# Loading x and storing the output in pairs of entries in a graph layer on one core

## What was changed

x is loaded two entries at a time, one transfer of 1 MB instead of two of 512 KB, with one semaphore for both; only entries 0 and 1, the first of all, are still loaded one by one. In the first pass the load of a pair of slots is issued when both slots have been read. In the second pass the two entries of a pair are stored in one transfer, after the seventh drain, and loaded in one transfer. The half-entry stores of the last pair stay. The bytes moved, the rows of 4 KB they consist of and the buffers stay as they were.

```diff
--- before.py
+++ after.py
@@ -163,7 +163,8 @@
         w_scaled = sem("w_scaled")
         w_back_turned = sem("w_back_turned")
         w_ready = sem("w_ready")
-        x_loaded = [sem(f"x_loaded{s}") for s in range(16)]
+        x_loaded = [sem(f"x_loaded{s}") if s % 2 == 0 else None for s in range(16)]
+        second_loaded = sem("second_loaded")
         g_loaded = [sem(f"g_loaded{s}") for s in range(NB)]
         dve_step = sem("dve_step")
         pool_step = sem("pool_step")
@@ -218,7 +219,7 @@
         xb_made = sem("xb_made")
         prod_done = sem("prod_done")
         drained = sem("drained")
-        out_stored = [sem(f"out_stored{s}") for s in range(4)]
+        out_stored = [sem(f"out_stored{s}") for s in range(2)]
 
         block = ctx.enter_context(nc.Block())
 
@@ -301,21 +302,26 @@
         @block.sync
         def _(sp):
             def load_x(slot, e):
-                sp.dma_start(x1[slot], x[e, :, :]).then_inc(x_loaded[slot], 16)
+
+                tile = (xring if slot < 8 else region_a)[:, slot % 8:slot % 8 + 2, :]
+                sp.dma_start(tile, x[bass.ds(e, 2), :, :].rearrange("e p n -> p e n")).then_inc(x_loaded[slot], 16)
+
+            def load_first(slot):
+                sp.dma_start(x1[slot], x[slot, :, :]).then_inc(second_loaded if slot else x_loaded[0], 16)
 
             def load_gumbel(i):
                 sp.dma_start(gum[i], gumbel_block[i, :, :]).then_inc(g_loaded[i], 16)
 
 
-            load_x(0, 0)
-            load_x(1, 1)
+            load_first(0)
+            load_first(1)
             sp.dma_start(w_in, adj).then_inc(w_loaded, 16)
-            for s in range(2, 16):
+            for s in range(2, 16, 2):
                 load_x(s, s)
             sp.dma_start(bias_c[:, :], bias.rearrange("(p a) -> p a", a=1)).then_inc(bias_loaded, 16)
             with sp.Fori(1, GROUPS // 4) as it:
-                for s in range(16):
-                    sp.wait_ge(h_made, it * 16 + (s - 15))
+                for s in range(0, 16, 2):
+                    sp.wait_ge(h_made, it * 16 + (s - 14))
                     load_x(s, it * 16 + s)
 
 
@@ -330,39 +336,34 @@
                     sp.wait_ge(h_made, 4 * GROUPS - 15 + s)
                 load_gumbel(i)
 
-            for s in range(4):
-                if s % 2 == 0:
-                    sp.wait_ge(adj_made, sim_upto(3 + s // 2))
+            for s in range(0, 4, 2):
+                sp.wait_ge(adj_made, sim_upto(3 + s // 2))
                 load_x(s, s)
             sp.wait_ge(rrow_done, 2)
             load_x(4, 4)
-            load_x(5, 5)
             sp.wait_ge(tt_hi, 9)
             sp.wait_ge(tt_lo, 9)
             sp.wait_ge(t_made, 2)
             load_x(6, 6)
-            load_x(7, 7)
-
-            def store(p, u, e):
-                sp.wait_ge(drained, 7 * p + (6 + e))
-                slot = 2 * (u % 2) + e
-                sp.dma_start(out[2 * p + e, :, :], gout[:, slot, :]).then_inc(out_stored[slot], 16)
+
+            def store(p, u):
+                sp.wait_ge(drained, 7 * p + 7)
+                slot = 2 * (u % 2)
+                sp.dma_start(out[bass.ds(2 * p, 2), :, :].rearrange("e p n -> p e n"),
+                             gout[:, slot:slot + 2, :]).then_inc(out_stored[slot // 2], 16)
 
             with sp.Fori(0, PAIRS // 4 - 1) as it:
                 for u in range(4):
-                    for e in range(2):
-                        store(it * 4 + u, u, e)
-                    for e in range(2):
-                        load_x(2 * u + e, it * 8 + (2 * u + e + 8))
+                    store(it * 4 + u, u)
+                    load_x(2 * u, it * 8 + (2 * u + 8))
             for u in range(3):
-                for e in range(2):
-                    store(PAIRS - 4 + u, u, e)
+                store(PAIRS - 4 + u, u)
 
             for nth, e, c in ((4, 0, 1), (5, 1, 1), (6, 0, 0), (7, 1, 0)):
                 sp.wait_ge(drained, 7 * (PAIRS - 1) + nth)
-                sp.dma_start(halves(out[B - 2 + e, :, :])[c], halves(gout[:, 2 + e, :])[c]).then_inc(out_stored[2 + e], 16)
-            for s in range(4):
-                sp.wait_ge(out_stored[s], 16 * (PAIRS // 2 + s // 2))
+                sp.dma_start(halves(out[B - 2 + e, :, :])[c], halves(gout[:, 2 + e, :])[c]).then_inc(out_stored[1], 16)
+            for s in range(2):
+                sp.wait_ge(out_stored[s], 16 * (PAIRS // 2 + 3 * s))
 
 
         @block.gpsimd
@@ -511,7 +512,7 @@
 
             def x_and_bias(u, e, nth):
 
-                act.wait_ge(x_loaded[2 * (u % 4) + e], nth * 16 + (LOADS1 + 16))
+                act.wait_ge(x_loaded[2 * (u % 4)], nth * 16 + (LOADS1 + 16))
                 nc.scalar.activation(x_of(u, e), x_of(u, e), ACT.Identity, bias=bias_c[:, 0:1]).then_inc(xb_made, 1)
 
             def high_quarter(k):
@@ -623,7 +624,9 @@
                 last.then_inc(mv_made, 1)
 
             def tile_moments(it, u, k):
-                dve.wait_ge(x_loaded[4 * u + k], it * 16 + 16)
+                if isinstance(it, int) and (it, u, k) == (0, 0, 1):
+                    dve.wait_ge(second_loaded, 16)
+                dve.wait_ge(x_loaded[4 * u + k // 2 * 2], it * 16 + 16)
                 moments(x1[4 * u + k], u % 2, k, stats_made)
 
             def small(ins):
@@ -869,8 +872,7 @@
 
                 if i == 1:
                     dve.wait_ge(xb_made, 2 * p + 2)
-                    dve.wait_ge(out_stored[2 * (u % 2)], 8 * p + ((u % 2) * -8))
-                    dve.wait_ge(out_stored[2 * (u % 2) + 1], 8 * p + ((u % 2) * -8))
+                    dve.wait_ge(out_stored[u % 2], 8 * p + ((u % 2) * -8))
                 dve.wait_ge(prod_done, 7 * p + i)
                 dst = gout[:, 2 * (u % 2) + e, c * HALF:(c + 1) * HALF]
                 nc.vector.scalar_tensor_tensor(out=dst, in0=bank, scalar=w_back[:, 0:1],
```

## What the kernel has to compute

```python
h = jnp.maximum(_layernorm(x, axis=-1), 0.0)
# in the graph layer, with x = h:
xp = jnp.transpose(x, (2, 0, 1))                 # (1024, 64, 128)
x_avg = xp.mean(axis=1)                          # needs every entry
x_norm = x_avg / jnp.maximum(jnp.linalg.norm(x_avg, axis=-1, keepdims=True), 1e-12)
sim = (x_norm @ x_norm.T + 1.0) * 0.5
adj = (sim_flat + gumbel[:, 0] > 1.0 - sim_flat + gumbel[:, 1])
...                                              # common neighbours, W, deg, dinv
Wn = dinv[:, None] * W * dinv[None, :]
xw = jnp.einsum('nbt,to->nbo', xp, weight)
out = jnp.einsum('sd,sbt->dbt', Wn, xw) + bias
# result: x + transpose(out, (1, 2, 0))
```

## The kernel as it stood

| | |
|---|---|
| time, median of 3 runs | 845.06 us (844.61 to 845.88) |
| the profiled execution: its own time | 845.77 us |
| the profiled execution: its span | 843.9 us |
| TensorE (PE) busy | 808.4 us, 96% |
| VectorE (DVE) busy | 601.0 us, 71% |
| ScalarE (ACT) busy | 452.7 us, 54% |
| GpSimd (POOL) busy | 75.1 us, 9% |
| the x, gumbel and output transfers' queue | 109.13 MB, 34.0% of 16 engines' span |

### Its profile

How to read it: one execution, slowest core, us unless ns; L and a number is a source line. 1 busy time by engine, 2 the same in 40 slices (tenths; PEclk the granted TensorE clock), 3 DMA queues, 4 the chain that set the end, 5 groups by cost and what they waited for, 6 DMA issues and landing times.

```text
span 843.9 us, 13485 instructions
## 1 busy us (share of the span) xinstructions
PE 808.4 (96%) x4718; PEld 419.3 (50%) x4718; DVE 601.0 (71%) x917; ACT 452.7 (54%) x514; POOL 75.1 (9%) x97
## 2 busy tenths in 40 slices
PE   2998899999899999999999999999999999999998
PEld 1543364644345555555555555555555555555553
DVE  7999476799766666666666666666666666666663
ACT  3888742654355555555555555555555555555550
POOL 3777710000000000000000000000000000000000
PEclk9999999999999999999999999999999999999999
DMA  9999922013322222222222222222222222222111
GB/s 361 405 396 354 389 89 100 2 50 139 111 100 100 101 100 100 100 99 99 99 99 99 99 99 99 99 99 99 99 99 99 99 99 99 99 102 111 56 56 75
DMA packets 29401, 109.47 MB, mean 130 GB/s; under 512 B 3392, under 2 KB 3520, under 8 KB 28352
## 3 DMA queue, kind: packets, MB, share of 16 engines
q1 hardware_dynamic: 29376, 109.13, 34.0%
HBM read 75.56 MB, written 33.55 MB: 129 GB/s over the span
## 4 chain that ended last, share of the span: by engine, by line
PE 84%; issue 5%; DVE 5%; ACT 3%; POOL 3%; DMA 1%; POOLq 0%; SPq 0%; ACTq 0%; DVEq 0%
PE psum L1162 63%; PE psum L1153 9%; PE psum L1175 4%; PE psum L997 3%; ACT tt L425 1%; POOL rn L394 1%; PE psum L1112 1%; PE psum L979 1%; DMA xring<-in_x_dram 1%; DVE tt L739 1%; PE psum L1066 1%; DVE gout L758 1%; POOL tt L406 0%; DVE region_a L692 0%; PE psum L1038 0%
## 5 line engine op out<-in xcount | busy, mean ns | idle before, releaser
L1162 PE MATMUL psum<-tt,aop 128*128 128x512 f16 x1260 | 280.8, 381 | 3.2 <-DVE gout L876 3.2
L1162 PE MATMUL psum<-tt,region_a 128*128 128x512 f16 x1260 | 279.1, 379 | 0.4 <-DVE gout L876 0.4
L1162 PEld LDWEIGHTS psum<-tt,aop 128*128 128x128 f16 x1260 | 122.3, 98 | 146.9 <-issue 6.1
L1162 PEld LDWEIGHTS psum<-tt,region_a 128*128 128x128 f16 x1260 | 122.1, 98 | 142.6 <-issue 0.9
L885 DVE SCALAR_TENSOR_TENSOR gout<-psum,w_back,gout 128x512 f32<-128x512 f32 x90 | 67.4, 749 | 64.8 <-PE psum L1162 64.8
L876 DVE SCALAR_TENSOR_TENSOR gout<-psum,w_back,xring 128x512 f32<-128x512 f32 x120 | 89.4, 746 | 25.6 <-PE psum L1162 24.4
L580 ACT ACTIVATE s<-psum 128x512 f32<-128x512 f32 x28 | 16.7, 597 | 152.8 <-PE psum L1153 152.8
L893 DVE TENSOR_TENSOR region_a<-region_a 128x1024 f16<-128x1024 f32 x56 | 68.6, 1225 | 32.9 <-ACT region_a L571 32.9
L1153 PEld LDWEIGHTS psum<-w,region_a 128*128 128x128 f16 x1344 | 79.7, 98 | 13.4 <-issue 0.5
L1153 PE MATMUL psum<-w,region_a 128*128 128x128 f16 x1344 | 84.2, 219 | 0.0
L474 ACT ACTIVATE region_a<-s 128x512 f16<-128x512 f32 x60 | 37.8, 630 | 70.0 <-DVE s L943 27.8
(11 more groups left out here) (146 smaller groups left out, 682.4 us busy)
## 6 DMA issues: line engine op xcount, KB each, us to landing
xring<-in_x_dram SPq DMA_DIRECT2D x96, 512.0 KB, 4.7
out_dram<-gout SPq DMA_DIRECT2D x62, 512.0 KB, 2.7
region_a<-in_x_dram SPq DMA_DIRECT2D x32, 512.0 KB, 9.7
region_a<-in_L_gnn_gumbel_dram SPq DMA_DIRECT2D x3, 1024.0 KB, 6.9
gout<-in_L_gnn_gumbel_dram SPq DMA_DIRECT2D x2, 1024.0 KB, 9.0
xring<-in_L_gnn_gumbel_dram SPq DMA_DIRECT2D x2, 1024.0 KB, 12.8
tt<-in_L_gnn_gumbel_dram SPq DMA_DIRECT2D x1, 1024.0 KB, 11.9
out_dram<-gout SPq DMA_DIRECT2D x4, 256.0 KB, 2.0
```

The lines of the kernel that those rows point to most:

```text
L1162: mm = nc.tensor.matmul(bank, a[:, j * P:(j + 1) * P], tt[:, t, part, j, :], start=(opens and j == 0 and a is hi and part == 0), stop=(j = ...
```

## Expected

Transfers were taken to set the pace at the start, TensorE in the second pass. Sum: 845.1 + 1.3 (entry 2 later) - 0.2 (fewer issues) + 0 (second pass) = 846.2 us, range 844.9 to 847.6.

## Measured

New time over old: 1.0015, so close to no change.

| | before | after |
|---|---|---|
| time, median of 20 runs each | 844.57 us (843.56 to 845.88) | 845.75 us (844.78 to 846.89) |
| ratio after to before | | 1.0015, 95% interval 1.0008 to 1.0022 |
| the profiled execution: its time, its span | 845.77, 843.9 us | 845.70, 843.8 us |

The change costs 845.75 - 844.57 = 1.18 us, 0.14% of the median (0.15% by the ratio in the table): within 0.2%, but clear of noise. The profiled execution of before ran 845.77 - 844.57 = 1.2 us above its own median, and the one of after at its median. So the two spans agree although the medians don't, and the difference can't be read from the ends of these two traces.

What follows compares the result with a forecast made beforehand.

Steps and rivals of the forecast that it cites:

- way to the other side: First pass: VectorE waits again once or twice for entries 4 to 7, some 1.3 us each; 848 us; slower given 0.30.
- 0.2 us taken off for fewer issues: At the start: fewer than six issues may bring entry 3 in some tenths earlier, so 0.2 us comes off.
- nothing later takes it back: After the start: first normalised entry and TensorE's first 24 matmuls move with entry 2's delay, up to 1.3 us, unrecovered.

## Review

### Why the prediction was right, and where it was off

**The main cause.** The change made the kernel 1.18 us slower (844.57 to 845.75 us), and the cause is one transfer at the start: entries 2 and 3 land as one, so VectorE begins the moments of entry 2 (the sums for its mean and variance) 1.1 us later in the traces, and everything to the end moves. With this transfer alone changed the kernel took 846.08 against 844.56 us. With the whole change but this transfer it took 844.67 us. With all transfers as before and only a wait for entry 3 ahead of entry 2 it took 845.80 against 844.65 us.

That nothing behind the start matters can be read from the traces too. TensorE's first unbroken run of 24 matmuls is the piece of the chain to look at. Its rows, from the chains of six kernels, the changed kernel first, then the one with only entries 2 and 3 together, the change with entries 2 and 3 one by one, the one with only the second pass changed, the one that waits for entry 5 and the one that waits for entry 3 (start, length):

```profile
16.56 12.19 PE psum L999 x24
```
```profile
16.75 12.31 PE psum L1004 x24
```
```profile
15.50 12.92 PE psum L1004 x24
```
```profile
15.54 12.83 PE psum L995 x24
```
```profile
18.61 12.92 PE psum L999 x24
```
```profile
16.78 12.82 PE psum L999 x24
```

| trace | entry 2 begun | run of 24 ends | span | span less that end |
|---|---|---|---|---|
| before | 8.79 | 28.78 | 843.9 | 815.1 |
| the change | 9.17 | 28.75 | 843.8 | 815.1 |
| only entries 2 and 3 together | 9.35 | 29.06 | 844.2 | 815.1 |
| the change, entries 2 and 3 one by one | 8.09 | 28.42 | 843.6 | 815.2 |
| second pass alone | 8.10 | 28.37 | 843.5 | 815.1 |
| waiting for entry 5 | 11.22 | 31.53 | 846.6 | 815.1 |
| waiting for entry 3 | 9.38 | 29.60 | 844.7 | 815.1 |

The last column is the same to 0.1 us (815.1 or 815.2) with the later loads and stores in transfers of 512 KB or of 1 MB. So the larger transfers of the second pass, and those of the first pass behind the first ones, cost and bring nothing, and the whole difference between any two of these traces is made before 32 us.

**Step by step.** The prediction said that the second pass is worth 0 us, since TensorE paces it and the 1.9 us later store meets a buffer with a pair's time to spare. That held: the second pass alone measured 844.83 against 844.56 us with 1.0 inside its interval, and its trace agrees to 0.1 us behind the first run of matmuls. It said that VectorE would wait for no other load afterwards. That held in the changed kernel. In its list of waits only the waits for entries 0 and 2 are left (us in total, times, longest):

```profile
DVE stats L613 <- DMA xring<-in_x_dram: 6.0, 2, 4.1
```

The way to the other side that it named, VectorE waiting again for entries 4 and 5 because they land together, at 1.3 us a time, did come in the kernel with the whole change but entries 2 and 3 one by one: a wait of 0.75 us before entry 4, at 11.87 us. It cost nothing there: the span behind the run of 24 was 815.2 us, and the time 844.67 against 844.56 us.

It said that entry 2 would be begun up to 1.3 us later because its partner has to land, that some 0.2 us would come back from fewer issues, and that the rest would reach the end: +1.1 us in sum. Measured was +1.18 us. The mechanism is right. That the size came out so close is luck in part, since two inputs of it were off by as much and cancelled. Entry 3 was taken to land at about 10.0 us, because VectorE read it at 10.08 us. But VectorE had merely been busy with entry 2 until then; where it waited for entry 3, in three other traces, entry 3 was there by 9.17 to 9.38 us. And the 8.79 us at which entry 2 was begun belongs to an execution that was itself 1.2 us above the median of its kernel; in the two other traces that load entry 2 by itself and don't wait for a later entry it is 8.09 and 8.10 us. Both were too late by about 0.7 us or a little more, so their difference of 1.3 us came out near the 9.17 - 8.10 = 1.07 us of the traces (1.25 us with only entries 2 and 3 together, 1.28 us with only the wait for entry 3). The predicted time itself, 846.2 us, lies 0.45 us above the measured 845.75 us, because it was added to a median of three runs, 845.06 us, where twenty runs of before gave 844.57 us. An instruction that starts without a wait gives only an upper bound on when its data landed.

The 0.2 us taken off for fewer issues was not shown. SyncE did spend less (three issues in 1.46 us instead of six in 3.69 us, and in 2.85 to 3.25 us in the other traces with six), but with single transfers entry 2 was begun at 9.38 us when it had to wait for entry 3, and with the pair at 9.17 and 9.35 us. The difference of 0.0 to 0.2 us is inside what one execution differs from another.

The step "nothing later takes it back" holds for the medians and the longest wait, but not for each single execution. The first matmuls run at half the pace of the later ones: in the changed kernel's trace weight loads start 0.85 us apart (18.43 to 19.28 us) and then 0.43 us apart.

```profile
18.43 0.34 PEld L999 LDWEIGHTS psum<-cache,ident 128*128 128x128 f32 x1 [0.52 <-issue]
19.28 0.34 PEld L999 LDWEIGHTS psum<-cache,ident 128*128 128x128 f32 x1 [0.52 <-ACT cache L426]
20.00 0.19 PEld L999 LDWEIGHTS psum<-cache,ident 128*128 128x128 f32 x1 [0.38 <-issue]
20.43 0.19 PEld L999 LDWEIGHTS psum<-cache,ident 128*128 128x128 f32 x1 [0.24 <-issue]
```

Where the pace rises early, the run of 24 is short: 12.19 us in this trace against 12.82 us in the kernel that only waits for entry 3. So 12.83 - 12.19 = 0.64 us of the 1.02 us by which the run began later than in the second pass alone was given back in this one execution, and its span is only 0.3 us longer (843.8 against 843.5 us). The trace of before lies as high for another reason: entry 2 was begun there 0.7 us later than at 8.10 us. Between them these two hide the 1.18 us from the spans. By the Trainium skill (TensorE: Matmul & The Clock Gate, "What's actually happening") the moment at which the clock rises differs between runs, so that the same kernel has a different number of slow matmuls in each. The traces fit that, with 12.19 to 12.92 us for the same 24 matmuls, but each is one execution of another kernel, so they don't show it for one kernel by itself.

**What the larger transfer could have brought.** The Trainium skill (DMA: Bandwidth & Descriptors, "Measured") advises batching to at least 1 MiB for at least three quarters of peak, by a table taken with transfers issued from GpSimd. It didn't pay here, where SyncE issues them. With many transfers of 512 KB queued one behind another the first pass already moved 405 and 396 GB/s in its second and third slices, and with 1 MB it moved 408 and 399 GB/s. Behind entry 2 VectorE waited for no load in either kernel, so there was no wait to shorten. What did act is that one semaphore, waited for once, now stands for two entries. By the Trainium skill (DMA: Bandwidth & Descriptors, "Why a DMA increments its semaphore by 16 and not by 1") only the full count of a transfer says that all its data has landed. The trace agrees: VectorE's wait for entry 2 ended at 9.17 us, not at about 8.1 us.

### What to carry to other kernels

A larger transfer delays its first part until its last part is in. Where a compute engine stands waiting for that part, as at the start of a kernel, this is a loss of up to one part's landing time (here 1.1 us for 512 KB), and it goes through to the end if the chain has no slack; keep the first loads small, whatever the later ones are. Behind the start, where transfers were already queued one behind another or TensorE paced the stage, fewer and larger ones changed nothing here.

To see whether a change at the start reaches the end, subtract the end of the first piece that is common to all traces from the span: here 815.1 or 815.2 us in every one, which places whatever differs between these executions ahead of 32 us. And an instruction that starts without a wait says only that its data had landed by then, not when: take a landing time from an instruction that did wait.

### What the runs showed that was not expected

The same 24 matmuls took 12.19 to 12.92 us, and the moment at which the pace rose didn't simply follow their start. The first weight load at the quick pace starts at 20.00 to 20.54 us in the five traces whose run began between 15.50 and 16.75 us, at 21.71 us in the one that began at 16.78 us, and at 23.65 us in the one that began at 18.61 us. The granted clock in the rows did not show this: for 16 to 20 us of the changed kernel it reads 1.00, while the matmuls ran at half their later pace. In this view the columns are the stretch, its length, the busy time of PE, PEld, DVE, ACT and POOL, the granted clock, the DMA share and GB/s.

```profile
16.00:20.00 4.00, 3.44 (x4) 1.51 (x5) 4.00 (x14) 2.87 (x4) 3.26 (x5) 1.00 1.03 414
...
224.00:228.00 4.00, 3.79 (x10) 1.37 (x11) 0.72 (x2) 0.49 (x1) 0.00 (x0) 0.58 0.74 275
```

The second row is a fall toward the lower level, 1.2 GHz, that the rows do show, right after TensorE had stood idle for most of 220 to 224 us (0.96 us busy of 4.00). The fall is enough for a mean of 0.998 over the span: (1 - 0.58) x 4.00 = 1.7 us of 843.8 us is 0.2%. All seven traces are of executions with a mean of 0.997 or 0.998, so the table above holds for these.

Executions also differ by about 1 us with their mean granted clock over the span. Before, 8 of the 27 runs beside the experiments had a mean of 1.000 and a median of 843.69 us, and 19 had 0.997 or 0.998 and a median of 844.67 us. After, 8 of 20 runs had 1.000 and 845.01 us, and 12 had 0.997 or 0.998 and 846.04 us. The change costs 1.3 to 1.4 us in either group (the two sets were not run side by side), so the group an execution falls in is no part of its cost; what decides between the two was not tried. It can shift a median of few runs, though: with VectorE waiting for entry 5, two of the five runs had 1.000 and lie at 848.16 and 848.26 us, and the median of the other three is 849.07 us, 4.5 and 4.4 us above the like group of before, where the medians of all runs differ by 3.9 us.
